# First product of the first expert layer: one float32 product replaced by three single pass products on split operands

## The chip, the core and the metric

The kernel runs on one core of a Trainium2 chip. The metric is the device time of one execution in microseconds (us); the time before is 2693.89 us, the median of 3 runs (2690.0 to 2704.63).

## The reference, cut to what matters

The program is two layers of a graph network, each followed by a mixing block and by an expert layer. The change touches only the first expert layer, which sends each of 3125 rows to two of eight experts:

```python
x = x + _L0_ffn_ref(_layernorm(x)[None], gate_w, gate_b, W1, b1, W2, b2)[0]
# gate: softmax over 8 experts, the two largest are kept and weigh the outputs
# expert e: gelu(x @ W1[e] + b1[e]) @ W2[e] + b2[e]
# x: 3125 x 256;  W1: 8 x 256 x 512;  W2: 8 x 512 x 256;  all float32
```

## The kernel before, in words

**Units.** The pairs of row and chosen expert are sorted by expert and cut into `NUN` = 32 units of `UT` = 256 rows, and all 32 are always run. A unit belongs to one expert. Its hidden width of 512 is `MT` = 4 parts of 128 columns, its input width of 256 is `H` = 2 halves of 128.

**GpSimd** gathers the 256 rows of a unit from DRAM into `xtok` (two indirect transfers, L1095); it issues those of unit u once TensorE has turned unit u-2 (`xg_T`).

**TensorE** turns the rows with four transposes (`x_turn`, L1631). `expert_up(u, f)` (L1642) makes part f of the hidden layer: two plain float32 products, one for each half, of a 128 x 128 block of W1 by 128 x 256 turned rows, into one of the two banks of `pb`, which alternate by f. `expert_down(u, f)` (L1653) makes four products more with the activated part: two row tiles, each 256 columns wide, that add over f into the unit's output banks. The order is written out: in step n = 4u + f, first the *next* step's `expert_up`, then, where f is 2, `x_turn(u + 2)`, then `expert_down(u, f)`. So around the end of unit u the order is up(u+1, 0), down(u, 3), up(u+1, 1), down(u+1, 0), up(u+1, 2), down(u+1, 1), up(u+1, 3), x_turn(u+3), down(u+1, 2), up(u+2, 0), down(u+1, 3).

`expert_up(u, f)` waits for the turned rows (`xg_up`), for the unit's W1 (`uw_ld`), and for a free bank (`gf_done`, counted by ScalarE's gelu two parts earlier). `expert_down(u, f)` waits for the gelu of its part.

**ScalarE** runs one instruction for each part, the gelu out of `pb` into `hid` (L2211), as soon as `up_ps` says that the part is there.

**VectorE** copies the turned rows out of PSUM into `xtT` (`x_keep(u)`, L3260), adds the second bias to the output in two halves (`keep_y(u)`, L3272), and in units 8 to 14 also does work for the next layer after that unit's `x_keep` (L3279 to L3291, `split` at L2594). Its order in iteration u is `keep_y(u-1)`, `x_keep(u+2)`, then that extra work.

**SyncE** issues the transfers in order: for unit u it waits for each half of `keep_y(u)` (`yo_go`), stores it (L879), and then loads the W1 of unit u+3 (512 KB, `up_weights`, L871) into `e1`, which has three buffers. Behind the load for unit 3 it issues once some 25 loads for the next layer (L863). The loads for units 0 to 2 are issued ahead of the stage.

`hi_lo_products` (L628) is the helper that the other products of this kernel use: for two operands that are each held as an upper and a lower part in the type `R32` (fp32r), it issues three products into one bank, upper by upper, upper by lower, lower by upper.

Of the kernel before, what the change touches and what calls it, by code (L numbers as in the profile page):

```python
# [18 lines left out]
F32 = mybir.dt.float32  # L19
R32 = mybir.dt.float32r  # L20
I32 = mybir.dt.int32
ALU = mybir.AluOpType
ACT = mybir.ActivationFunctionType
AX = mybir.AxisListType

P = 128
D = 256
H = D // P
# [4 lines left out]
NG = NT // GT  # L33
# [59 lines left out]
NL = 4  # L93
# [5 lines left out]
MT = 4  # L99
# [23 lines left out]
F_MOE = NL * F_LAYER  # L123
NUN = 32
UT = 2 * P
# [33 lines left out]
def build(nc, ctx, a, out):  # L159
# [3 lines left out]
    def sb(name, shape, dt=F32, scope=ctx):  # L163
        return scope.enter_context(nc.sbuf_tensor(name, shape, dt))
# [78 lines left out]
    pb = ctx.enter_context(nc.psum_tensor("pb", [P, 2, 512], F32))  # L243
    pt = ctx.enter_context(nc.psum_tensor("pt", [P, 2, 512], F32))
# [120 lines left out]
    s6m = ExitStack()  # L365
    e1 = sb("e1", [P, 3, H, MT * P], F32, s6m)
    e2 = sb("e2", [P, NE, MT, D], F32, s6m)
    hid = sb("hid", [P, MT, UT], F32, s6m)
    hn2 = sb("hn2", [TP, GT, D], F32, s6m)
    xtT = sb("xtT", [P, 2, H, UT], F32, s6m)  # L370
    be6 = sb("be6", [P, NE, D], F32, s6m)
    xtok = sb("xtok", [P, 4, D], F32, s6m)
    yo = sb("yo", [P, 2, D], F32, s6m)
# [18 lines left out]
    ohb = sb("ohb", [P, 2, 2, GT, P], R32, s6m)  # L392
    oha = sb("oha", [TP, 2, 2, GT, 2 * NUN], R32, s6m)
    cc = sb("cc", [TP, NT, NE], F32, s6m)
    s6m.close()
    s6 = ExitStack()
    xT = [sb(f"xT{k}", [P, NG, H, GT * TS], R32, s6) for k in range(2)]
# [9 lines left out]
    s7k = ExitStack()  # L407
# [4 lines left out]
    s7k = ExitStack()  # L412
# [7 lines left out]
    s7k = ExitStack()  # L420
# [10 lines left out]
    s7k = ExitStack()  # L431
    aw = sb("aw", [P, H, D], F32, s7k)
    awx = [sb(f"awx{k}", [P, H, D], R32, s7k) for k in range(2)]
    s7k.close()
    kv = sb("kv", [TP, GT * 2 * H, P + 4], F32, s7)
    kvm = sb("kvm", [TP, GT, 2 * AH], F32, s7)
    wmean = sb("wmean", [P, H, AH, 2], F32, s7)
    s7k = ExitStack()
    trow1 = sb("trow1", [TP, GT, 2, D], R32, s7k)
    s7k.close()  # L440
    s7k = ExitStack()
    kvq = sb("kvq", [TP, GT, 2, D], F32, s7k)
    s7k.close()
    mw = [sb(f"mw{k}", [P, 2 * H, D], R32, s7) for k in range(2)]
    mw_end = sb("mw_end", [P, GT * 2 * D - 4 * H * D], F32, s7)
# [125 lines left out]
    s = {}  # L571
# [17 lines left out]
    past = {}  # L589
    for new, old, value in (("e_ld0", "wq_ld", 128), ("e_ld1", "bo_ld", 128), ("e_ld2", "wvo_ld", 128), ("e_ld3", "sm_ld", 320),  # L590
                            ("row2_st0", "row_st", 32 * NG + 16), ("row2_st1", "x_ld", 32), ("x_ld1", "p7_ld", 0), ("x_ld2", "p9_ld", 0),
                            ("x_ld3", "f_ld0", 0), ("x_ld4", "f_ld1", 0), ("be6_ld", "w_ld", 48),
                            ("z_add", "tn_T", NL), ("z_ve", "cx_ps", NL), ("z_nr", "cx_go", NL), ("hot_w", "bq_ps", NL), ("b1_go", "bq_ev", NL),
                            ("tab_go", "tn_go", NL), ("acc1_0", "ta_go", NL), ("xg_ld0", "gat0", 16 * GC * NCG), ("xg_ld1", "gat1", 16 * GC * NCG),
                            ("xg_T", "n_T", 3 * NG * NL), ("xg_up", "n_hi", 3 * NG * NL),
                            ("yo_go", "m_add", 3 * NG * NL), ("uw_ld0", "msg_st0", 16 * NCG), ("uw_ld1", "msg_st1", 16 * NCG), ("uw_ld2", "msg_ld0", 8 * NCG), ("yo_st0", "w1_ld", 48), ("yo_st1", "w2_ld", 64),
                            ("rw5", "gat0", 16 * GC * NCG + 16 * NUN), ("rw6", "gat1", 16 * GC * NCG + 16 * NUN), ("ch_used", "bc_ps", NL * NG),
                            ("cg_ld0", "rw0", 0), ("cg_ld1", "rw1", 0), ("cg_ld2", "rw2", 0), ("cg_ld3", "rw3", 0),
                            ("cg_used", "d_add", GT * NL * NG), ("tr_hi", "q_hi", 3 * NG * NL)):
        s[new], past[new] = s[old], value  # L600
# [27 lines left out]
    def hi_lo_products(ps, lhs, rhs, first=True, last=True):  # L628

        for n, (l, r) in enumerate(((0, 0), (0, 1), (1, 0))):  # L630
            mm = nc.tensor.matmul(ps, lhs(l), rhs(r), start=first and n == 0, stop=last and n == 2)  # L631
        return mm
# [78 lines left out]
    def _(sp):  # L711
# [155 lines left out]
        def up_weights(u):  # L867

            if u >= 3:
                sp.wait_ge(s["up_ps"], F_MOE + (u - 2) * MT)  # L870
            sp.dma_start(e1[:, u % 3, :, :], a["L0_ffn_W1"][expert_of(experts, u)].rearrange("o (h p) n -> p (o h) n", p=P)  # L871
                         ).then_inc(s[f"uw_ld{u % 3}"], 16)

# [295 lines left out]
    def _(pe):  # L1169
# [32 lines left out]
        for w in range(2):  # L1202
            for h in range(H):
                last = nc.tensor.matmul(pb[:, 1, 8 + (w * H + h) * MH:8 + (w * H + h + 1) * MH],
                                        wfr[:, w, h * P:(h + 1) * P], attT[:, :], start=True, stop=True)
# [29 lines left out]
        for t in range(NT):  # L1235
# [4 lines left out]
            for h in range(H):  # L1240
                last = hi_lo_products(pa[0:TP, t % 3, 0:TW], lambda l: hT[l][:, h, t % GT, 0:TP], lambda r: wcat[r][:, h, :], h == 0, h == H - 1)
# [305 lines left out]
        for n in range(NCG):  # L1547
            b = n % 2
            pe.wait_ge(s["msg_one"], n + 1)
            for q in range(PR):  # L1550
# [4 lines left out]
                for c in (2 * q, 2 * q + 1):  # L1555
                    last = nc.tensor.matmul(wbank[q][0:MF + 1, 0:(MH + 1) * W], msg[:, b, c, 0:MF + 1],  # L1556
                                            ohx[:, b, c].rearrange("p k w -> p (k w)"), start=c == 2 * q, stop=c == 2 * q + 1)
                last.then_inc(s["win_ps"], 1)
        with pe.If(rest_flag(pe) == 1):
            pe.wait_ge(s["win_used"], NPR)  # L1560
            with pe.Fori(0, NCG * NW) as w:
                for c in range(CG):
# [4 lines left out]
                                     start=c == 0, stop=c == CG - 1).then_inc(s["ra_mm"], 1)  # L1567
# [48 lines left out]
        for g in range(NG):  # L1616
            pe.wait_ge(s["hot_w"], past["hot_w"] + (g + 1) * GT)
            for k in range(2):
                for j in range(GT):
                    last = nc.tensor.matmul(pg[:, 0, 0:2 * NUN], hot_b(g)[0:TP, k, j, :], oha[:, g % 2, k, j, :],  # L1620
                                            start=g == 0 and k == 0 and j == 0, stop=g == NG - 1 and k == 1 and j == GT - 1)
# [13 lines left out]
        def expert_up(u, f):  # L1635

            F = F_MOE + u * MT + f
            pe.wait_ge(s["xg_up"], past["xg_up"] + u + 1)
            pe.wait_ge(s[f"uw_ld{u % 3}"], past[f"uw_ld{u % 3}"] + 16 * (u // 3 + 1))
            pe.wait_ge(s["gf_done"], F + 1)  # L1640
            for k in range(H):
                last = nc.tensor.matmul(pb[:, f % 2, 0:UT],  # L1642
                                        e1[:, u % 3, k, f * P:(f + 1) * P], xtT[:, u % 2, k, :], start=k == 0, stop=k == H - 1)
            last.then_inc(s["up_ps"], 1)

        def expert_down(u, f):
# [29 lines left out]
        for n in range(NUN * MT):  # L1676
            u, f = divmod(n, MT)
# [36 lines left out]
        with pe.If(rest_flag(pe) == 1):  # L1714
            with pe.Fori(0, NU * NT) as w:
                for c in range(UC):
                    pe.wait_ge(s["rb_oh"], w * UC + (c + 1))
                    for k in range(2):
                        last = nc.tensor.matmul(pb[0:TP, 0, 0:D], ohs1[:, 0:TP], x_rows[:, 0, c, k * D:(k + 1) * D],
                                                start=c == 0 and k == 0, stop=c == UC - 1 and k == 1)  # L1720
# [42 lines left out]
        for h in range(H):  # L1763
            for k in range(H):
                last = nc.tensor.transpose(pt[:, h, k * P:(k + 1) * P], rwf[:, k, h * P:(h + 1) * P], ident[:, :])
# [180 lines left out]
    def _(act):  # L1946
# [252 lines left out]
        for g in range(NG):  # L2199
            act.wait_ge(s["dve_go"], 9 + RR + g)  # L2200
            for j in range(GT):
                nc.scalar.mul(oha[:, g % 2, :, j, :], oha[:, g % 2, :, j, :].bitcast(F32), idf[:, g * GT + j:g * GT + j + 1]).then_inc(s["hot_w"], 1)
        nc.scalar.activation(hid[:, 0, 0:1], ones[:, 0:1], ACT.Gelu).then_inc(s["act_go"], 1)
        act.wait_ge(s["act_go"], ACT_GO + 1)
        act.wait_ge(s["b1_go"], past["b1_go"] + 1)
        for u in range(NUN):
            for f in range(MT):
                F = F_MOE + u * MT + f
                act.wait_ge(s["up_ps"], F + 1)
                act.wait_ge(s["act_used"], F + 1)  # L2210
                nc.scalar.activation(hid[:, f, :], pb[:, f % 2, 0:UT], ACT.Gelu, bias=b1u[:, u, f:f + 1]).then_inc(s["gf_done"], 1)  # L2211
        act.nop().then_inc(s["f_hi"], NUN * MT)
        act.wait_ge(s["yo_go"], past["yo_go"] + 2 * NUN)
        act.wait_ge(s["y_ps"], Y_EXP + 2 * NUN)
# [164 lines left out]
    def _(dve):  # L2379
        me = Tally(s["dve_w"])  # L2380
# [864 lines left out]
        dve.wait_ge(s["pe_go"], 11 + RR)  # L3245
        dve.wait_ge(s["tab_go"], past["tab_go"] + 1)
        nc.vector.tensor_copy(tabi[:, :], pg[:, 0, 0:2 * NUN]).then_inc(s["tab_go"], 1)
        for f in range(MT):
            me.link(dve, nc.vector.tensor_tensor(hits, own, b1r[:, :, f].unsqueeze(1).to_broadcast(by_unit), ALU.mult))
            me.link(dve, nc.vector.tensor_reduce(b1u[:, :, f], hits, AX.X, ALU.add))  # L3250
# [4 lines left out]
        def x_keep(u):  # L3255

            dve.wait_ge(s["xg_T"], past["xg_T"] + u + 1)
            if u >= 2:
                dve.wait_ge(s["up_ps"], F_MOE + (u - 1) * MT)
            nc.vector.tensor_copy(xtT[:, u % 2], pt[:, u % 2, :].rearrange("p (k n) -> p k n", k=H)).then_inc(s["xg_up"], 1)  # L3260

        def keep_y(u):

# [33 lines left out]
                split([w[:, h, k, :].rearrange("p (a c) -> p a c", c=AD) for w in kvw], w3[:, :, (k + 1) * AD:(k + 2) * AD])  # L3297

        x_keep(0)
        x_keep(1)  # L3300
        dve.wait_ge(s["pe_go"], 12 + RR)
        me.link(dve, nc.vector.tensor_copy(bnp[:, :, :, :].rearrange("p n k (e h) -> p (n k) e h", h=H),
# [2 lines left out]
        for u in range(NUN):  # L3305
            if u:
                keep_y(u - 1)
            if u + 2 < NUN:
                x_keep(u + 2)
            if u == 8:  # L3310
                dve.wait_ge(s["p7_ld"], 32 + 16 * 25)
                centre_bias()
            if u in (9, 10):
                centre_weights(u - 9)
            if u in (11, 12):
                split_weights(u - 11)
            if u in (13, 14):
                split([w[:, u - 13, :] for w in awx], aw[:, u - 13, :])
# [221 lines left out]
        for h in range(H):  # L3540
            at = slice(h * P, (h + 1) * P)
# [170 lines left out]
```

## Time and profile before

| what | value |
|---|---|
| median of 3 runs | 2693.89 us |
| the profiled execution's own time | 2691.82 us |
| its span | 2690.1 us |
| mean granted TensorE clock | 0.936 |
| TensorE busy (PE) | 2428.9 us (90%) |
| VectorE (DVE), ScalarE (ACT), GpSimd (POOL) busy | 1738.7, 1352.7, 1244.5 us |
| L1642 in the chain that ended last | 4% of the span |

PE is TensorE, PEld its weight loads, SPq SyncE's queue of transfers. A time in a timeline is counted from the start of the span. The profiled execution took 1.7 us more than its span. A plain float32 product has two records in the trace, so the 256 products of L1642 are 512 records. The granted clock is 1.00 at 2.4 GHz and 0.50 at 1.2 GHz.

### The profile page before, as it was taken

What the parts mean: (1) busy time and instruction counts of PE and PEld (TensorE: products, weight loads), DVE (VectorE), ACT (ScalarE), POOL (GpSimd) and SP (SyncE); (2) the same over time, 40 slices, a digit from 0 to 9 for tenths busy, and PEclk for the clock granted to TensorE, in tenths of its full rate; (3) what the DMA queues carried; (4) which work ended last, traced back from release to release, by engine and by line L of the source; (5) the groups of instructions that cost most, each with busy time, mean ns of one, the idle gap of its engine ahead of it and who ended that gap; (6) DMA issues with size and microseconds to landing.
All of it is one profiled execution on the core that took longest, in us unless ns stands there. A gap on an engine that the chain in (4) does not pass through costs nothing. (4 is left out here: it accounts for less than half of the span.)

```text
span 2690.1 us, 46341 instructions
## 1 busy us (share of the span) xinstructions
PE 2428.9 (90%) x16026; PEld 2242.4 (83%) x16026; DVE 1738.7 (65%) x4274; ACT 1352.7 (50%) x2913; POOL 1244.5 (46%) x1402
## 2 busy tenths in 40 slices
PE   6888999899989998997999699966888999999998
PEld 6778998899988997996668688855778799998998
DVE  6666877678767776764656523246876677677565
ACT  4334656466545655555553322233234366665687
POOL 1323454245524551564876232245767377776000
PEclk9789999999999999999997599977989699999899
DMA  5211112111121111124223354536666076775011
GB/s 119 67 39 40 40 43 76 32 40 43 43 66 38 44 46 48 45 58 101 79 84 91 106 169 144 144 111 179 199 194 193 17 215 200 219 220 177 24 36 32
DMA packets 150284, 259.75 MB, mean 97 GB/s; under 512 B 35713, under 2 KB 95884, under 8 KB 149926
## 3 DMA queue, kind: packets, MB, share of 16 engines
q0 software_dynamic: 49632, 145.61, 19.9%
q1 hardware_dynamic: 100422, 111.17, 13.7%
q8 instruction: 132, 2.16, 0.3%
q14 instruction: 98, 0.80, 0.1%
HBM read 219.88 MB, written 36.82 MB: 95 GB/s over the span
## 5 line engine op out<-in xcount | busy, mean ns | idle before, releaser
L974 POOL DMA_INDIRECT gat<-table,srcT x400 | 414.2, 1036 | 352.9 <-DVE m L2820 230.3
L1129 POOL DMA_INDIRECT x_rows<-table,srcT x392 | 402.2, 1026 | 176.9 <-issue 122.7
L631 PE MATMUL pa<-w,act 128*125 128x256 f32 x2400 | 359.2, 288 | 13.0 <-DVE act L2579 12.8
L631 PE MATMUL pb<-hT,w 128*128 128x378 f32 (+1 forms) x1920 | 337.2, 312 | 1.8 <-DVE hT L2655 1.0
L631 PEld LDWEIGHTS pa<-w,act 128*125 128x125 f32 x2400 | 314.6, 187 | 17.7 <-DVE act L2579 17.6
L631 PEld LDWEIGHTS pb<-hT,w 128*128 128x128 f32 x1920 | 287.7, 190 | 4.1 <-DVE hT L2655 1.8
L2278 ACT ACTIVATE gf<-pb,bne 128x378 f32<-128x378 f32 (+1 forms) x320 | 193.9, 606 | 154.9 <-PE pb L631 143.5
L2579 DVE TENSOR_TENSOR act<-gf,act 128x378 fp32r<-128x378 f32 (+1 forms) x320 | 153.8, 483 | 106.7 <-ACT act L1996 104.9
L1993 ACT ACTIVATE gf<-pb,b1s 128x378 f32<-128x378 f32 (+1 forms) x320 | 165.6, 517 | 108.2 <-PE pb L631 98.3
L631 PE MATMUL pb<-xT,fw 128*128 128x378 f32 (+1 forms) x960 | 158.8, 316 | 0.0
L1996 ACT ACTIVATE act<-gf 128x378 fp32r<-128x378 f32 (+1 forms) x320 | 149.8, 468 | 10.1
L2211 ACT ACTIVATE hid<-pb,b1u 128x256 f32<-128x256 f32 x128 | 60.6, 473 | 185.0 <-PE pb L1642 185.0
L631 PE MATMUL pb<-act,fw 128*128 128x378 f32 (+1 forms) x960 | 153.4, 309 | 0.0
L3555 DVE TENSOR_TENSOR act<-gf,act 128x378 fp32r<-128x378 f32 (+1 forms) x180 | 87.8, 488 | 101.3 <-ACT act L2282 100.6
L1095 POOL DMA_INDIRECT xtok<-table,tabi x64 | 61.4, 959 | 190.2 <-PE pt L1631 139.7
L631 PEld LDWEIGHTS pb<-xT,fw 128*128 128x128 f32 x960 | 146.1, 196 | 1.4 <-issue 1.3
L631 PEld LDWEIGHTS pb<-act,fw 128*128 128x128 f32 x960 | 141.7, 190 | 0.0
L2178 ACT ACTIVATE ohx<-ohx,ex 128x48 f32<-128x48 f32 x400 | 94.4, 321 | 84.3 <-DVE ohx L3018 84.3
L1642 PE MATMUL pb<-xtT,e 128*128 128x256 f32 x512 | 132.9, 382 | 2.3 <-DVE xtT L3260 2.3
L1730 PE MATMUL pg<-x_rows,oh 128*125 128x256 f32 x632 | 105.1, 294 | 27.4 <-DMA x_rows<-table,srcT 17.8
L1052 POOL TENSOR_TENSOR ohx<-ohx,ex 128x576 f32<-128x576 f32 x80 | 110.0, 1396 | 35.5 <-DVE ohx L3018 35.2
L1556 PE MATMUL pa<-ohx,msg 128*65 128x240 f32 x480 | 106.5, 372 | 15.7 <-POOL ohx L1052 12.6
(513 smaller groups left out, 5602.5 us busy)
## 6 DMA issues: line engine op xcount, KB each, us to landing
e<-in_L_ffn_W_dram SPq DMA_DIRECT2D x40, 512.0 KB, 4.1
spill<-m SPq DMA_DIRECT2D x80, 170.0 KB, 1.9
msg<-spill SPq DMA_DIRECT2D x40, 340.0 KB, 2.9
yslots<-yo SPq DMA_DIRECT2D x64, 128.0 KB, 2.0
fraw<-in_L_ffn_W_dram SPq DMA_DIRECT2D x32, 256.0 KB
w1r<-in_L_mix_W_dram SPq DMA_DIRECT2D x7, 1024.0 KB, 5.0
gat<-table,srcT POOLq DMA_INDIRECT x400
x_rows<-table,srcT POOLq DMA_INDIRECT x392, 3.7
```

What stands on the lines that cost most here:

```text
L631: mm = nc.tensor.matmul(ps, lhs(l), rhs(r), start=first and n == 0, stop=last and n == 2)
L974: pool.indirect_dma_start(out=gat[:, i % 2, c, :], out_offset=None, in_=table0, in_offset=bass.IndirectOffsetOnAxis(ap=srcT[:, i * GC + c: ...
L1052: nc.gpsimd.tensor_tensor(ohx[:, n % 2, at, 0:MH - 1, :], ohx[:, n % 2, at, MH:MH + 1, :].to_broadcast([P, k, MH - 1, W]), ex[:, cols, 0:M ...
L1129: pool.indirect_dma_start(out=x_rows[:, n % UB, c, :].bitcast(F32), out_offset=None, in_=table1, in_offset=bass.IndirectOffsetOnAxis(ap=sr ...
L1556: last = nc.tensor.matmul(wbank[q][0:MF + 1, 0:(MH + 1) * W], msg[:, b, c, 0:MF + 1], ohx[:, b, c].rearrange("p k w -> p (k w)"), start=c ...
L1642: last = nc.tensor.matmul(pb[:, f % 2, 0:UT], e1[:, u % 3, k, f * P:(f + 1) * P], xtT[:, u % 2, k, :], start=k == 0, stop=k == H - 1)
L1730: last = nc.tensor.matmul(to, oh1[:, n % UB, c, :], x_rows[:, n % UB, c, k * D:(k + 1) * D], start=c == 0 and k == 0, stop=c == UG - 1 and ...
L1993: nc.scalar.activation(gf[:, f % 2, 0:n], pb[:, f % 2, 0:n], func, bias=bias, scale=scale).then_inc(s["gf_done"], 1)
L1996: nc.scalar.activation(act_[0][:, f % 4, 0:n], gf[:, f % 2, 0:n], ACT.Copy).then_inc(s["f_hi"], 1)
L2178: last = nc.scalar.mul(ohx[:, b, c, MH - 1, :], ohx[:, b, c, MH, :], ex[:, n * CG + c, MH - 1:MH])
L2278: nc.scalar.activation(gf[:, f % 2, 0:n], pb[:, f % 2, 0:n], func, bias=bias, scale=scale).then_inc(s["gf_done"], 1)
L2579: nc.vector.tensor_tensor(act_[1][:, f % 4, 0:n], gf[:, f % 2, 0:n], act_[0][:, f % 4, 0:n], ALU.subtract).then_inc(s["f_lo"], 1)
```

## The change

The first product of every unit takes its two operands in two parts each and goes through `hi_lo_products`. `e1s[0]` and `e1s[1]` are the upper and lower parts of W1, with two buffers each; `xtT[0]` and `xtT[1]` those of the turned rows. ScalarE makes the upper part of W1 (`up_upper`), VectorE the lower (`up_lower`) and both parts of the rows. `us_hi` and `us_lo` are the two counts.

```diff
     for f in range(MT) of expert_up(u, f), TensorE:
-            pe.wait_ge(s[f"uw_ld{u % 3}"], past[f"uw_ld{u % 3}"] + 16 * (u // 3 + 1))
+            pe.wait_ge(s["us_lo"], past["us_lo"] + u * MT + f + 1)
             pe.wait_ge(s["gf_done"], F + 1)
             for k in range(H):
-                last = nc.tensor.matmul(pb[:, f % 2, 0:UT],
-                                        e1[:, u % 3, k, f * P:(f + 1) * P], xtT[:, u % 2, k, :], start=k == 0, stop=k == H - 1)
+                last = hi_lo_products(pb[:, f % 2, 0:UT], lambda l: e1s[l][:, u % 2, k, f * P:(f + 1) * P],
+                                      lambda r: xtT[r][:, u % 2, k, :], k == 0, k == H - 1)
     up_weights(u), SyncE:
             if u >= 3:
-                sp.wait_ge(s["up_ps"], F_MOE + (u - 2) * MT)
+                sp.wait_ge(s["us_lo"], past["us_lo"] + (u - 2) * MT)
     ScalarE:
+        def up_upper(u, f):
+            if f == 0:
+                act.wait_ge(s[f"uw_ld{u % 3}"], past[f"uw_ld{u % 3}"] + 16 * (u // 3 + 1))
+            at = slice(f * P, (f + 1) * P)
+            nc.scalar.activation(e1s[0][:, u % 2, :, at], e1[:, u % 3, :, at], ACT.Copy).then_inc(s["us_hi"], 1)
+        for u in range(2):
+            for f in range(MT):
+                up_upper(u, f)
         for u in range(NUN):
             for f in range(MT):
                 act.wait_ge(s["up_ps"], F + 1)
                 act.wait_ge(s["act_used"], F + 1)
                 nc.scalar.activation(hid[:, f, :], pb[:, f % 2, 0:UT], ACT.Gelu, bias=b1u[:, u, f:f + 1]).then_inc(s["gf_done"], 1)
+                if u + 2 < NUN:
+                    up_upper(u + 2, f)
     VectorE:
+        def up_lower(u, f):
+            dve.wait_ge(s["us_hi"], past["us_hi"] + u * MT + f + 1)
+            at = slice(f * P, (f + 1) * P)
+            nc.vector.tensor_tensor(e1s[1][:, u % 2, :, at], e1[:, u % 3, :, at], e1s[0][:, u % 2, :, at], ALU.subtract).then_inc(s["us_lo"], 1)
+        for f in range(MT):            # ahead of the sums of b1u
+            up_lower(0, f)
     x_keep(u):
-            nc.vector.tensor_copy(xtT[:, u % 2], pt[:, u % 2, :].rearrange("p (k n) -> p k n", k=H)).then_inc(s["xg_up"], 1)
+            me.link(dve, nc.vector.tensor_copy(xtT[0][:, u % 2], turned))
+            nc.vector.tensor_tensor(xtT[1][:, u % 2], turned, xtT[0][:, u % 2], ALU.subtract).then_inc(s["xg_up"], 1)
     iteration u of the loop over units:
             if u:
                 keep_y(u - 1)
             if u + 2 < NUN:
+                for f in range(MT):
+                    up_lower(u + 2, f)
                 x_keep(u + 2)
```

`up_lower(1, f)` for the four parts stands between `x_keep(0)` and `x_keep(1)`.

## Rows read from the trace of the kernel before

**Rows 1.** The page's groups: line, engine, shapes, count, busy us and mean ns, idle before.

```profile
L1642 PE MATMUL pb<-xtT,e 128*128 128x256 f32 x512 | 132.9, 382 | 2.3 <-DVE xtT L3260 2.3
L2211 ACT ACTIVATE hid<-pb,b1u 128x256 f32<-128x256 f32 x128 | 60.6, 473 | 185.0 <-PE pb L1642 185.0
```

**Rows 2.** Busy time by stretch: us, then PE, PEld, DVE, ACT, POOL, clock, DMA share, GB/s.

```profile
1541.50:1779.00 237.50, 236.73 (x1150) 207.79 (x1150) 56.56 (x118) 60.59 (x128) 61.59 (x60) 0.99 0.47 142
```

**Rows 3.** Timeline of one unit: start, us, engine, line; weight loads of TensorE mark its pace.

```profile
1641.06 0.84 PEld L1642 LDWEIGHTS pb<-xtT,e 128*128 128x128 f32 x4
...
1648.41 0.84 PEld L1642 LDWEIGHTS pb<-xtT,e 128*128 128x128 f32 x4
...
1649.27 0.84 PEld L1653 LDWEIGHTS pa<-e,hid 128*128 128x128 f32 x4
```

**Rows 4.** Timeline of TensorE: single pass products at clock 1.00, then at 0.50.

```profile
2168.19 1.58 PE L631 MATMUL pa<-fw,actb 128*125 128x256 f32 x12
2169.61 0.40 PE L1730 MATMUL pg<-x_rows,oh 128*125 128x256 f32 x2
...
2513.42 2.92 PE L631 MATMUL pb<-xT,fw 128*128 128x252 f32 x12
2516.14 3.06 PE L631 MATMUL pb<-act,fw 128*128 128x378 f32 x12
```

**Rows 5.** Groups by shape: making upper and lower parts on ScalarE and VectorE.

```profile
L1996 ACT ACTIVATE act<-gf 128x252 fp32r<-128x252 f32 x160 | 66.4, 415 | 5.1
L2579 DVE TENSOR_TENSOR act<-gf,act 128x252 fp32r<-128x252 f32 x160 | 65.9, 417 | 73.4 <-ACT act L1996 72.8
L2644 DVE TENSOR_TENSOR nT<-pt,nT 128x500 fp32r<-128x500 f32 x40 | 27.0, 676 | 11.1 <-ACT nT L2021 10.8
```

**Rows 6.** Timeline, end of the same unit: output additions, stores, load of W1.

```profile
1648.50 0.42 DVE L3272 TENSOR_TENSOR yo<-pa,be 128x256 f32<-128x256 f32 x1 [0.92 <-PE pa L1653]
...
1648.95 0.80 SPq L879 DMA_DIRECT2D yslots<-yo  x2
...
1649.93 0.39 SPq L871 DMA_DIRECT2D e<-in_L_ffn_W_dram  x1
```

**Rows 7.** Line L871, 1600 to 1700 us: issue of the load to its landing.

```profile
DMA to landing us min/median/max: 3.6/3.7/4.3
```

**Rows 8.** Waits of SyncE in the stage: us in total, times, longest.

```profile
SPq L879 <- DVE yo L3272: 201.0, 31, 28.2
```

**Rows 9.** Timeline of SyncE: loads for units 3 and 4.

```profile
1553.48 0.39 SPq L871 DMA_DIRECT2D e<-in_L_ffn_W_dram  x1
...
1566.92 1.05 SPq L879 DMA_DIRECT2D yslots<-yo  x2
1568.15 0.40 SPq L871 DMA_DIRECT2D e<-in_L_ffn_W_dram  x1
```

**Rows 10.** Timeline of VectorE: work for the next layer ahead of an output addition.

```profile
1616.84 0.69 DVE L3260 COPY xtT<-pt 128x512 f32<-128x512 f32 x1 [4.22 <-PE pt L1631]
...
1619.32 0.41 DVE L3272 TENSOR_TENSOR yo<-pa,be 128x256 f32<-128x256 f32 x1
```

**Rows 11.** Timeline of TensorE: first products after long idle times, in brackets.

```profile
534.04 0.35 PE L1432 MATMUL pa<-b2x,minus 128*125 128x256 f32 x1 [2.85 <-DVE z L2679]
...
815.29 0.55 PE L1432 MATMUL pa<-b2x,minus 128*125 128x256 f32 x1 [2.86 <-DVE z L2679]
...
1249.40 1.69 PE L631 MATMUL pa<-w,act 128*125 128x256 f32 x12 [3.02 <-DVE act L2579]
```

**Rows 12.** Busy time by stretch, around those idle times.

```profile
535.00:540.00 5.00, 5.00 (x29) 4.55 (x27) 2.37 (x10) 1.15 (x3) 1.95 (x3) 0.68 0.13 31
...
815.00:820.00 5.00, 4.71 (x18) 4.37 (x19) 3.10 (x13) 0.03 (x1) 2.89 (x4) 0.50 0.18 45
820.00:825.00 5.00, 4.83 (x33) 4.33 (x31) 3.07 (x7) 3.75 (x9) 0.84 (x1) 0.85 0.05 17
...
1250.00:1255.00 5.00, 2.31 (x18) 1.83 (x17) 3.01 (x9) 3.35 (x3) 3.32 (x1) 1.00 0.49 149
```

More of the change, by code:

```diff
@@ L369, in build @@
     hn2 = sb("hn2", [TP, GT, D], F32, s6m)
-    xtT = sb("xtT", [P, 2, H, UT], F32, s6m)
+    xtT = [sb("xtT", [P, 2, H, UT], R32, s6m)]
     be6 = sb("be6", [P, NE, D], F32, s6m)
@@ L394, in build @@
     cc = sb("cc", [TP, NT, NE], F32, s6m)
+    e1s = [sb("e1s0", [P, 2, H, MT * P], R32, s6m)]
     s6m.close()
@@ L433, in build @@
     awx = [sb(f"awx{k}", [P, H, D], R32, s7k) for k in range(2)]
+    xtT.append(sb("xtT1", [P, 2, H, UT], R32, s7k))
     s7k.close()
@@ L442, in build @@
     kvq = sb("kvq", [TP, GT, 2, D], F32, s7k)
+    s7k.close()
+    s7k = ExitStack()
+    e1s.append(sb("e1s1", [P, 2, H, MT * P], R32, s7k))
     s7k.close()
@@ L592, in build @@
                             ("x_ld3", "f_ld0", 0), ("x_ld4", "f_ld1", 0), ("be6_ld", "w_ld", 48),
-                            ("z_add", "tn_T", NL), ("z_ve", "cx_ps", NL), ("z_nr", "cx_go", NL), ("hot_w", "bq_ps", NL), ("b1_go", "bq_ev", NL),
+                            ("z_add", "tn_T", NL), ("z_ve", "cx_ps", NL), ("z_nr", "cx_go", NL), ("hot_w", "bq_ps", NL), ("b1_go", "bq_ev", NL), ("us_hi", "bq_go", NL), ("us_lo", "km_go", NL * NG),
                             ("tab_go", "tn_go", NL), ("acc1_0", "ta_go", NL), ("xg_ld0", "gat0", 16 * GC * NCG), ("xg_ld1", "gat1", 16 * GC * NCG),
@@ L3259, in x_keep @@
                 dve.wait_ge(s["up_ps"], F_MOE + (u - 1) * MT)
-            nc.vector.tensor_copy(xtT[:, u % 2], pt[:, u % 2, :].rearrange("p (k n) -> p k n", k=H)).then_inc(s["xg_up"], 1)
+            turned = pt[:, u % 2, :].rearrange("p (k n) -> p k n", k=H)
+            me.link(dve, nc.vector.tensor_copy(xtT[0][:, u % 2], turned))
+            nc.vector.tensor_tensor(xtT[1][:, u % 2], turned, xtT[0][:, u % 2], ALU.subtract).then_inc(s["xg_up"], 1)
         def keep_y(u):
@@ L3299, in _ @@
         x_keep(0)
+        for f in range(MT):
+            up_lower(1, f)
         x_keep(1)
@@ L3308, in _ @@
             if u + 2 < NUN:
+                for f in range(MT):
+                    up_lower(u + 2, f)
                 x_keep(u + 2)
```

## The prediction

> **What bounds the kernel now.** I read the page's groups first. The product that is to be replaced waited 2.3 us in all, while the gelu behind it waited 185.0 us for it and works 473 ns a piece [rows 1]. The busy time of the stretch says the same: TensorE works 236.73 of 237.50 us at clock 0.99, VectorE 56.56 and ScalarE 60.59 [rows 2]. So this stage is bound by TensorE's own pace, and its length goes into the span one for one: GpSimd's collection of the results waits for the last stored unit, and the next layer's products stand behind it.
>
> The timeline gives the pace. A unit goes from 1641.06 to 1648.41, 7.35 us; the first product's part takes 1649.27 - 1648.41 = 0.86 us, the second's, with as many records of the same width, the same [rows 3]. Eight such parts are 6.88 us, and the four transposes get the other 0.47. 32 units are 235.2 us.
>
> Then I looked at what feeds the stage, since the change moves the first reader of W1. The load of W1 for unit u+3 is issued behind the output of unit u: down(u, 3) leaves TensorE at 1648.41, the additions start at 1648.50, the stores go out from 1648.95, the load from 1649.93 [rows 6], and it lands 3.7 us after its issue (3.6 to 4.3) [rows 7]. That is 1.52 + 3.7 = 5.2 us after the unit's end. SyncE spends 201.0 us waiting for those additions [rows 8], so nothing but them sets when the load goes. Before the change this is hidden well: the first reader of the tile is up(u+3, 0), almost two units (some 14 us) after the end of unit u.
>
> **The change, part by part.**
>
> *The products.* Six single pass products take the place of two float32 ones. Twelve of 256 columns take 2169.61 - 2168.19 = 1.42 us at full clock, 0.118 us each [rows 4]; these have weights 125 wide instead of 128, and I take the same. Six are 0.71 us, so a part saves 0.15 us, a unit 0.60 (7.35 becomes 6.75), and all 128 parts 19 us, if TensorE still bounds the stage.
>
> *ScalarE's copies.* 128 copies of 128 x 256. The nearest row is 415 ns for 252 columns [rows 5]; I take 0.43. With the gelu's 0.47 that is 0.90 us in a part of 6.75 / 4 = 1.69 us: as work it fits. VectorE gets 128 subtractions of 0.42 and a subtraction out of PSUM for each unit of about 0.69 (676 ns for 500 columns [rows 5]), some 76 us in all, beside 56.56: that fits too.
>
> *Where the copies stand.* ScalarE works in order, and the copy for unit u+2 stands behind the gelu of unit u. In unit u+1 the program has gelu(u+1, 0), upper(u+3, 0), gelu(u+1, 1), and so on, and upper(u+3, 0) waits for the load of unit u+3. But up(u+1, 0) stands ahead of down(u, 3) on TensorE, so gelu(u+1, 0) is done near the end of unit u, when that load has not even been issued. ScalarE then stands for the whole way: addition, two stores, issue, landing. Queued behind the copy are the gelus 1 to 3 of unit u+1; down(u+1, 1) waits for gelu(u+1, 1), and the output of unit u+1, which frees the next load, waits for down(u+1, 3). It is a closed loop with no slack that could be used up once: every unit pays. The waits on SyncE (`us_lo` for `up_ps`) do not matter, as the lower parts of unit u are long made.
>
> The loop, from the end of down(u, 3), in us: 1.52 to the issue and 3.7 to the landing [rows 6, 7]; 0.1 for ScalarE to wake (estimate, from the some 0.1 us between TensorE's end and the addition in [rows 6]); the copy 0.43; the gelu 0.47 [rows 1]; 0.1 for TensorE to wake. That is 6.32. Meanwhile TensorE has only up(u+1, 1), down(u+1, 0), up(u+1, 2) to do, 0.71 + 0.86 + 0.71 = 2.28, and idles 4.04 us. Then it has down(u+1, 1), up(u+1, 3), x_turn, down(u+1, 2), up(u+2, 0), down(u+1, 3): 0.86 + 0.71 + 0.47 + 0.86 + 0.71 + 0.86 = 4.47. The period is 6.32 + 4.47 = 10.79 us at full clock. It holds for the units in whose loop a load younger than the first three is copied: u+3 from 3 to 31, so 29 units (1 to 29). Units 0, 30 and 31 take 6.75.
>
> *The clock.* The new idle time of 4.04 us is longer than any in the trace with which I can compare, and it comes in each of 29 units. After idle times of 2.85 and 2.86 us [rows 11] the granted clock is 0.68 over 5 us, and 0.50 and 0.85 over 10 us [rows 12]. With levels of 1.00 and 0.50 that is 2 x 0.32 x 5 = 3.2 us and 2 x (0.50 + 0.15) x 5 = 6.5 us at 1.2 GHz, a loss of 1.6 and 3.25 us of work. After one of 3.02 us [rows 11] the next 5 us were at 1.00 [rows 12]. At 0.50 products take twice as long: twelve of 252 columns take 2516.14 - 2513.42 = 2.72 us, 0.227 each [rows 4]. Bounds for a unit: 0 (it stays high), and all of the 4.47 us at half clock, so 4.47 more. I take 1.6, from the nearer two of the three rows, since 4.04 us is longer than all of them.
>
> The Trainium skill speaks against this change here: "TensorE: Matmul & The Clock Gate", section "HAM oscillation — how this bites in real kernels", tells of a loop whose waits for a transfer lower the clock anew in each turn, so that every burst starts slow. By that rule the loss recurs in each of the 29 units; by [rows 12] alone it comes after two idle times of three. The sum above takes it in each, and would be 15 us less with two of three.
>
> *The start.* Eight copies (3.5 us) run on ScalarE while TensorE still waits for the gathered rows; VectorE's four subtractions (1.7 us) fall in its own idle time ahead of the first copy of turned rows. Only the one subtraction of x_keep(0) is on the path: +0.7, with bounds of 0 and 4.
>
> *SyncE's other loads.* Behind the load for unit 3 it issues the next layer's loads until 1566.92, and the load for unit 4 goes at 1568.15, 14.67 us after that for unit 3 [rows 9]. A period of 12.4 asks for it after 12.4, so unit 2 waits 2.3 us more, and their traffic may delay a landing by as much: +4, bounds 0 and 10.
>
> *VectorE's other work.* In units 8 to 14 work of 0.7 to 2 us stands between x_keep and the output addition (from 1616.84 + 0.69 to 1619.32 in unit 9 [rows 10]). In the new order x_keep(u+3) ends about when the addition is due: gelu(u+1, 3) at 8.1 in the loop, copy to 9.0, subtraction to 9.4, x_keep of 1.4 to 10.8. So this work, hidden today, delays the store and the load behind it; seven units with some 10 us in all, of which the slower clock hides half: +5, bounds 0 and 10.
>
> **Sum.** Period 10.79 + 1.6 = 12.4 us. 29 x 12.4 + 3 x 6.75 = 359.6 + 20.3 = 379.9, against 235.2: +144.7. With 0.7, 4 and 5 it is +154. The profiled execution took 2691.8 us, so 2846; it lies 2 us below the median of the runs shown, well inside the uncertainty here.
>
> **The rivals.**
>
> *Same loop, clock stays high.* 29 x 10.79 + 20.3 = 333.2, +98; with 0.7, 4 and 7 (less slack on VectorE) +110: 2802. For it: the idle time of 3.02 us after which the clock stayed [rows 12]. Against it: the other two, and the length of 4 us.
>
> *Same loop, half clock throughout the burst.* Period 6.32 + 2 x 4.47 = 15.3; TensorE's 4.6 us of hidden work still fit the wait. 29 x 15.3 + 20.3 = 464, +229, with 5 of the rest 2926. For it: 6.5 us at half clock after the second idle time [rows 12]. Against it: a burst at half clock is unbroken work of 13 us, and elsewhere the clock came back within such a one.
>
> *The other side: the load is there in time.* If the copy found W1 landed, nothing would stand, and the stage would be 19 us shorter, less 0.7: 2673. The place is ScalarE's wait ahead of upper(u+3, 0), the price 0.60 us a unit gained, and it decides once the load lands ahead of gelu(u+1, 0), that is at the end of unit u. That asks for a load issued 3.7 us sooner, while it stands behind the output of unit u in SyncE's order, and SyncE is waiting for just that [rows 8]. Only a misreading of that order leads here. A tie, the stall just eating the gain, would need a stall of 0.6 us a unit; nothing near that is in the rows.
>
> **How the numbers follow.** The loop with a clock loss of one such time (2846) has 0.65; with the clock high (2802) 0.17; with half clock (2926) 0.13; the other side (2673) 0.04; a tie 0.01. Faster and slower mean by over 0.5%, about 13 us, which is what a measurement of this kernel can tell. So faster 0.04, same 0.01, slower 0.95. The range takes in both clock cases: 2790 to 2925.
>
> **What the changed profile would show.** In the stage: ScalarE waits at the copy of f = 0 for the transfer of W1, 29 times about 4 us; TensorE idles about 4 us a unit, released by the gelu, between up(u+1, 2) and down(u+1, 1); loads of W1 about 12.4 us apart instead of 7.35; granted clock between 0.7 and 0.9; a part of six products 0.71 us where the clock is high. Units 30 and 31 at about 6.8 us. Outside the stage nothing changes. The prediction is wrong if the load is issued or lands ahead of the unit's end, if gelus pass the waiting copy, or if the period is nearer to 8 than to 12.

## The result and the profile after

| | before | after |
|---|---|---|
| median of the runs | 2694.39 us (4 runs) | 2856.27 us (4 runs, 2855.34 to 2864.57) |
| span of the profiled execution | 2690.1 us | 2853.3 us |
| granted clock, mean | 0.936 | 0.918 |

The ratio is 1.0597, with a 95% interval of 1.0575 to 1.0619. That is 162 us slower; the forecast was 2846 us, with a range of 2790 to 2925.

First the load of W1 on SyncE and the first copy behind it on ScalarE, at a place where the granted clock is high (timeline of the kernel after; start, us, engine, line; in brackets the idle time and its releaser). The counterparts are [rows 6] and [rows 3].

```profile
1769.38 0.89 PEld L636 LDWEIGHTS pb<-xtT,e1s 128*128 128x128 f32 x6
1769.47 0.42 DVE L3300 TENSOR_TENSOR yo<-pa,be 128x256 f32<-128x256 f32 x1
1769.92 0.80 SPq L884 DMA_DIRECT2D yslots<-yo  x2
1770.90 0.39 SPq L876 DMA_DIRECT2D e<-in_L_ffn_W_dram  x1
1774.39 0.42 ACT L2215 ACTIVATE e1s<-e 128x256 fp32r<-128x256 f32 x1 [4.99 <-DMA e<-in_L_ffn_W_dram]
1774.71 0.46 ACT L2227 ACTIVATE hid<-pb,b1u 128x256 f32<-128x256 f32 x1
1775.30 0.73 PEld L1658 LDWEIGHTS pa<-e,hid 128*128 128x128 f32 x4 [3.47 <-issue]
...
1779.65 0.89 PEld L636 LDWEIGHTS pb<-xtT,e1s 128*128 128x128 f32 x6
```

Read it as the loop. The unit ends at 1769.38, where TensorE takes up the part behind down(u, 3). The load goes at 1770.90 (1.52 later), the copy starts when it has landed (3.49 after the issue), the gelu stands behind the copy, TensorE starts again 0.91 after the copy's start, and needs 4.35 to the unit's end at 1779.65. That is 10.27 us, where the step had 10.79 and the unit of before 7.35.

The waits of the stage in the kernel after (us in total, times, longest us): both new ones occur 29 times, once for each unit that was named.

```profile
ACT e1s L2215 <- DMA e<-in_L_ffn_W_dram: 167.7, 29, 7.5
...
PE pa L1658 <- ACT hid L2227: 117.9, 29, 5.8
```

TensorE's idle time of 117.9 / 29 = 4.1 us was forecast as 4.04; at full clock it is 3.27, as around 1775, and longer in units whose load goes or lands later. ScalarE's wait is 5.8 us each time, not the "about 4" of the forecast, whose own terms give 1.52 + 3.7 = 5.2 from the unit's end. Its 167.7 us cost nothing by themselves; what costs is the gelu queued behind.

Most units are slower than 10.27. In the unit below, unit 9, the clock was low at first (timeline of the kernel after, ScalarE's waiting copy and the weight loads of TensorE; then busy time by stretch, where the clock is the third value from the end):

```profile
1659.90 0.42 ACT L2215 ACTIVATE e1s<-e 128x256 fp32r<-128x256 f32 x1 [6.72 <-DMA e<-in_L_ffn_W_dram]
...
1660.81 0.50 PEld L1658 LDWEIGHTS pa<-e,hid 128*128 128x128 f32 x2 [5.20 <-issue]
1661.40 0.76 PEld L1658 LDWEIGHTS pg<-e,hid 128*128 128x128 f32 x2
1662.25 1.61 PEld L636 LDWEIGHTS pb<-xtT,e1s 128*128 128x128 f32 x6
1663.81 0.63 PEld L1636 LDWEIGHTS pt<-ident,xtok 128*128 128x128 f32 x4
1664.40 0.30 PEld L1658 LDWEIGHTS pa<-e,hid 128*128 128x128 f32 x2
...
1665.16 0.88 PEld L636 LDWEIGHTS pb<-xtT,e1s 128*128 128x128 f32 x6
...
1666.30 0.41 PEld L1658 LDWEIGHTS pg<-e,hid 128*128 128x128 f32 x2
1666.73 0.88 PEld L636 LDWEIGHTS pb<-xtT,e1s 128*128 128x128 f32 x6
```

```profile
1660.00:1665.00 5.00, 4.19 (x17) 3.77 (x18) 1.28 (x3) 2.43 (x7) 0.05 (x1) 0.66 0.01 3
1665.00:1670.00 5.00, 4.40 (x29) 3.93 (x27) 4.13 (x9) 0.47 (x1) 1.85 (x2) 1.00 0.21 65
```

The first group of six single pass products stretches over 1.61 us instead of 0.89; from 1664.4 on the pace is that of full clock. The copy starts at 1659.90, and the unit ends at 1666.73, 6.83 us later; where the clock is high, as above, it is 1779.65 - 1774.39 = 5.26. No transfer and no addition lies between these two moments, only TensorE's work and ScalarE's gelus and copies, so this distance measures the clock: over 28 units it is 7.00 us on average, 5.25 in three of them and 6.6 to 8.2 in the others. The busy time of the steady stretch (PE, PEld, DVE, ACT, POOL, then clock, DMA share, GB/s) has the mean clock, against 0.99 in [rows 2]:

```profile
1570.00:1910.00 340.00, 231.46 (x1161) 207.44 (x1161) 109.80 (x236) 80.70 (x215) 49.45 (x52) 0.83 0.29 85
```

From the first of the 29 waiting copies (1560.30) to the last (1917.09) there are 28 periods of 12.74 us on average. The next layer's first transposes start at 1958.98 instead of 1801.00: 158.0 of the 163.2 us of span are there when the stage is over. The other 5.2 are in the part behind it, which the change does not touch; its clock is 0.90 after and 0.91 before.

### The profile page after: what moved, and what is told of

Read it like the earlier page. It is cut to its first block and busy times, and to the rows that moved or that the text cites. A ratio compares the mean times of both kernels' runs of the same rounds, so it can differ in the third digit from the quotient of the medians.

```text
span 2853.3 us, 47141 instructions
## 1 busy us (share of the span) xinstructions
PE 2474.7 (87%) x16282; PEld 2291.1 (80%) x16282; DVE 1811.6 (63%) x4434; ACT 1389.2 (49%) x3041; POOL 1237.0 (43%) x1402
## 5 line engine op out<-in xcount | busy, mean ns | idle before, releaser
L1658 PE MATMUL pa<-e,hid 128*128 x384 | 131.5, 459 | 117.9 <-ACT hid L2227 117.9
L3270 DVE TENSOR_TENSOR e1s<-e,e1s 128x256 fp32r<-128x256 f32 x128 | 53.7, 425 | 236.4 <-ACT e1s L2215 236.4
L1658 PEld LDWEIGHTS pa<-e,hid 128*128 128x128 f32 x384 | 76.8, 229 | 129.6 <-issue 123.8
L636 PE MATMUL pb<-xtT,e1s 128*128 128x256 f32 x768 | 157.7, 348 | 4.0 <-DVE xtT L3288 4.0
L636 PEld LDWEIGHTS pb<-xtT,e1s 128*128 128x128 f32 x768 | 129.1, 222 | 14.8 <-DVE xtT L3288 4.2
```

What stands on the lines that cost most here:

```text
L1658: mm = nc.tensor.matmul(y_banks[u % 2][i][:, 0:D], hid[:, f, i * P:(i + 1) * P], e2[:, expert_of(experts, u), f, :].rearrange("p o d -> p ...
```

## The experiments

Each kernel ran beside the kernel before on the same chip, so the ratios are compared. A gain given in us from two ratios is their difference times 2694. Averages over a kernel's units are from one traced execution.

**Loads two units ahead.** SyncE's order moves, nothing else.

```diff
-        for u in range(3):
+        for u in range(5):
             up_weights(u)
 ...
-            if u + 3 < NUN:
-                up_weights(u + 3)
+            if u + 5 < NUN:
+                up_weights(u + 5)
```

> The changed kernel, but W1 is loaded two units sooner: five loads ahead of the loop, and behind the output of unit u the load of unit u+5, which takes the buffer of unit u+2, whose lower part is made by then. Theory (the stall is ScalarE's wait for a load issued too late, and nothing else is lost): no wait of ScalarE for W1 but perhaps one near unit 4 behind the next layer's loads; TensorE bounds the stage at 7.35 - 0.60 = 6.75 us a unit; 2694 - 19 = 2675 us, between 2668 and 2685. Rival (the copies, subtractions or single pass products themselves cost the time): it stays above 2800.

Measured: 2680.17 us, ratio 0.9925 (0.9911 to 0.9938), so 20 us below the kernel before, and 181 us below the changed kernel by the ratios. ScalarE waits for W1 once, 1.9 us. The stage is TensorE's again (timeline, weight loads; then busy time of the stage):

```profile
1650.59 0.89 PEld L636 LDWEIGHTS pb<-xtT,e1s 128*128 128x128 f32 x6
1651.40 0.73 PEld L1658 LDWEIGHTS pa<-e,hid 128*128 128x128 f32 x4
1652.16 0.88 PEld L636 LDWEIGHTS pb<-xtT,e1s 128*128 128x128 f32 x6
```

```profile
1541.00:1757.00 216.00, 215.56 (x1402) 201.69 (x1400) 122.00 (x270) 97.22 (x248) 60.37 (x59) 1.00 0.52 152
```

A first and a second product take 1652.16 - 1650.59 = 1.57 us together, which is the 0.71 + 0.86 of the forecast, against 1.72 before. All copies and subtractions of the change are in this kernel: the rival that blames the added work is out. This is also a version that beats both kernels.

**Copies one unit later.** The loads stay where they are.

```diff
-        for u in range(2):
-            for f in range(MT):
-                up_upper(u, f)
+        for f in range(MT):
+            up_upper(0, f)
 ...
-                if u + 2 < NUN:
-                    up_upper(u + 2, f)
+                if u + 1 < NUN:
+                    up_upper(u + 1, f)
```

VectorE's `up_lower` moves in the same way, from u + 2 to u + 1.

> The changed kernel with its loads where they are, but ScalarE and VectorE split W1 of unit u+1 during unit u instead of that of unit u+2. Theory: the copy asks for the load a unit later, 6.75 us behind the unit's end against the 5.3 that issue and landing take, so the loop is gone; only unit 4's load, issued behind the next layer's loads, is waited for, some 10 us once: 2685 us, between 2672 and 2700. Rival (the cost lies in the work added): above 2800, as for the changed kernel.

Measured: 2689.33 us, ratio 0.9957 (0.9941 to 0.9974), 12 us below the kernel before. ScalarE waits for W1 12.6 us in 7 units. So the stall goes whether the load comes sooner or its reader later: what made it was the distance between the two, not either's place.

**Plain product, copies one unit later.** As the last kernel, but the first product is the float32 one from `e1` and the upper part of the rows; the lower parts are made and not read.

> As the kernel with copies one unit later (ratio 0.9957 to the kernel before), but the first product is again one plain float32 product a half, from the loaded W1 and the upper part of the rows: copies, subtractions and waits are all there, and the lower parts are made and not read. Theory (added work on ScalarE and VectorE is free where nothing waits for it, and the gain is TensorE's alone): 1.000 with a bound of 1.003 for the start and unit 4's load. Rival (the added work costs something too): 1.004 or more, and then the products gain more than 11 us in the other kernel.

Measured: ratio 1.0031 (1.0015 to 1.0047), 2701.48 us. It lies at the bound given, some 8 us above the kernel before, and that is found in two places: TensorE once waits 5.2 us for the gelu behind unit 4's load, and the start is 2.1 us later. In the steady stretch the loads are 7.35 us apart, as before. The added work is free there; between this kernel and the one before it lie 0.74% or 20 us, which is the products' gain of 19. So the rival is right in part: the interval reaches its 1.004, the products gain more than 11 us, and the added work does cost some 8 us, at the start and at unit 4's load. SyncE's wait ahead of a load is again `up_ps` in this kernel and in the next one, as in the kernel before.

**Plain product in the changed kernel.** The stall is kept, the single pass products are not.

```diff
-                last = hi_lo_products(pb[:, f % 2, 0:UT], lambda l: e1s[l][:, u % 2, k, f * P:(f + 1) * P],
-                                      lambda r: xtT[r][:, u % 2, k, :], k == 0, k == H - 1)
+                last = nc.tensor.matmul(pb[:, f % 2, 0:UT], e1[:, u % 3, k, f * P:(f + 1) * P],
+                                        xtT[0][:, u % 2, k, :].bitcast(F32), start=k == 0, stop=k == H - 1)
```

> The copies, subtractions and waits of the changed kernel stay; the first product is again one plain float32 product a half, from the loaded W1 and the upper part of the rows (so the lower parts are made and not read). Theory (the stall alone makes the loss): the part behind the stall has two first products of 0.86 instead of 0.71, so the period is 0.3 us longer at equal clock, 29 x 0.3 + 3 x 0.6 = 10 us: 2866 us, between 2850 and 2885. Rival (single pass products are what lowers the clock or costs the time): near 2694.

Measured: 2865.45 us, ratio 1.0603 (1.0582 to 1.0624); the mean period is 13.18 us against 12.74. With the copies cleared above, the loss is the stall's. The products' kind changes it by little.

**Idle time filled.** TensorE works through the gap.

```diff
+            if f == 1 and 1 <= u <= NUN - 3:
+                for _ in range(18):
+                    nc.tensor.matmul(pt[:, u % 2, 0:P], ones[:, :], ones[:, :], start=True, stop=True)
             expert_down(u, f)
```

> The changed kernel with 18 plain float32 products of 128 columns (36 records, 3.9 us at full clock) written into a free bank in TensorE's idle time, ahead of down(u, 1) of units 1 to 29. Theory (the changed kernel's mean period of 12.8 us is 10.3 to 10.8 of the loop and 2 to 2.5 of lower clock): the clock stays at 1.00, the period falls to 10.3 to 10.8, and the time by 29 x 2.2 = 64 us, to about 2790 (2775 to 2805), with more work on TensorE than before. Rival (the clock costs nothing, since the wait for W1 hides it): 2856 or more.

Measured: 2820.87 us, ratio 1.045 (1.0432 to 1.0468): 40 us below the changed kernel, not 64. The direction holds, and the clock is 1.00 all the way, with TensorE busy for 303.69 of 320 us:

```profile
1570.00:1890.00 320.00, 303.69 (x2214) 288.01 (x2213) 115.77 (x247) 85.17 (x226) 49.25 (x52) 1.00 0.32 91
```

From the start of the copy to the unit's end it is now 5.32 us on average, against 7.00. The mean period is 11.53 us, not 10.3 to 10.8. The time from the load's issue to the start of the copy is 4.30 us on average here (3.96 in the changed kernel, 3.49 at the place shown above); that is 0.8 of the missing 1.2. Most of the rest is the work for the next layer, which stands ahead of the additions of units 8 to 14 and delays them by 10 us in all (timeline, unit 9): the addition of a unit that ended at 1655.53 starts at 1657.41.

```profile
1655.53 0.89 PEld L636 LDWEIGHTS pb<-xtT,e1s 128*128 128x128 f32 x6
1655.55 0.68 DVE L3319 TENSOR_REDUCE wmean<-qw 128x16 f32<-128x512 f32 x1
1656.26 0.17 DVE L3320 TENSOR_SCALAR wmean<-wmean 128x16 f32<-128x16 f32 x1
1656.47 0.69 DVE L3321 TENSOR_TENSOR qw<-qw,wmean 128x512 f32<-128x512 f32 x1
1657.20 0.29 DVE L3322 COPY rwf<-qw 128x256 f32<-128x256 f32 x1
1657.41 0.42 DVE L3303 TENSOR_TENSOR yo<-pa,be 128x256 f32<-128x256 f32 x1
```

**VectorE's other work in the wait.** The same work in the changed kernel, moved right behind `keep_y(u - 1)`.

> The changed kernel, but VectorE's work for the next layer in units 8 to 14 stands right behind keep_y(u-1), where VectorE waits for ScalarE's copy, instead of behind x_keep(u+2). Theory: in seven units the output addition and with it the load go out on time; 5 us less than the changed kernel (0 to 10): ratio to the kernel before 1.056 to 1.060. Rival (that work is hidden by the slower clock anyway): no change.

Measured: 2851.16 us, ratio 1.0584 (1.0566 to 1.0603). The interval overlaps that of the changed kernel: a gain of 3.5 us, or anything between none and some 11, so the times do not tell theory and rival apart. The traces say more. In the changed kernel unit 9 ends at 1666.73 (above), and its addition comes 1.8 us late, as it does in the filled kernel (timeline, VectorE and SyncE):

```profile
1666.07 0.69 DVE L3288 TENSOR_TENSOR xtT<-pt,xtT 128x512 fp32r<-128x512 f32 x1
1666.68 0.68 DVE L3316 TENSOR_REDUCE wmean<-qw 128x16 f32<-128x512 f32 x1
...
1668.54 0.41 DVE L3300 TENSOR_TENSOR yo<-pa,be 128x256 f32<-128x256 f32 x1
...
1669.96 0.39 SPq L876 DMA_DIRECT2D e<-in_L_ffn_W_dram  x1
```

So it is in units 8 to 12: their additions start 1.3 to 1.9 us after the unit's end, where 0.1 is usual, 8 us together. Those of units 13 and 14 are on time. The low clock hides little of that work. It comes ahead of the unit's last gelu and moves VectorE's split of the rows (L3288) back as far as the unit's end: here the split is done at 1666.76, in the unit shown at high clock at 1769.49, beside ends at 1666.73 and 1769.38. In the kernel of this experiment every addition starts 0.1 us after its unit's end. So the delay that the theory names is there and goes away, against the rival. But the traced execution, the slowest of the five, took 7.32 us from copy to unit's end instead of 7.00, 9 us in all, and that ate the gain. Why the clock cost more there is not shown.

**Load ahead of the stores.** SyncE waits for both additions, then issues the load, then the stores.

```diff
         for u in range(NUN):
-            for i in range(2):
-                sp.wait_ge(s["yo_go"], past["yo_go"] + 2 * u + i + 1)
+            sp.wait_ge(s["yo_go"], past["yo_go"] + 2 * u + 2)
+            if u + 3 < NUN:
+                up_weights(u + 3)
+            for i in range(2):
                 sp.dma_start(yslots[(2 * u + i) * P:(2 * u + i + 1) * P, :], yo[:, i, :]).then_inc(s[f"yo_st{i}"], 16)
-            if u + 3 < NUN:
-                up_weights(u + 3)
```

> The changed kernel, but SyncE, once both halves of a unit's output are added, issues the load of W1 first and the two stores behind it, instead of the other way. Theory (the loop runs through SyncE's issue of the load): the load goes one store's issue and a wake sooner after the second addition, 0.5 to 0.6 us a unit (the first store's issue lies beside the second addition already), and may land sooner for standing ahead of 256 KB of stores in the queue, up to 0.5 us; 29 x 0.5 to 1.1: 15 to 32 us below the changed kernel (ratio to the kernel before 1.048 to 1.054). Rival (the wait is set by the transfer's own traffic or by the gathers, not by when it is issued): no change, 1.060.

Measured: 2847.78 us, ratio 1.0574 (1.0555 to 1.0593). About 6 us less than the changed kernel, with overlapping intervals, where 15 to 32 were expected: a miss. The timeline shows why:

```profile
1613.68 0.42 DVE L3300 TENSOR_TENSOR yo<-pg,be 128x256 f32<-128x256 f32 x1
...
1614.28 0.39 SPq L876 DMA_DIRECT2D e<-in_L_ffn_W_dram  x1
1614.72 0.94 SPq L886 DMA_DIRECT2D yslots<-yo  x2
...
1618.21 0.42 ACT L2215 ACTIVATE e1s<-e 128x256 fp32r<-128x256 f32 x1 [5.03 <-DMA e<-in_L_ffn_W_dram]
```

The load goes 0.60 us after the start of the second addition instead of 1.00 (1770.90 - 1769.90 in the changed kernel), but its copy starts 3.93 us after its issue instead of 3.49; over the 29 units it is 4.21 on average instead of 3.96. The transfer engines move less for 1.5 us and then are near full (busy by stretch; the last two columns are the share and GB/s):

```profile
1614.27:1615.77 1.50, 1.50 (x10) 1.24 (x9) 0.00 (x0) 0.00 (x0) 0.00 (x0) 1.00 0.38 101
1615.77:1618.27 2.50, 0.05 (x1) 0.00 (x0) 0.00 (x0) 0.06 (x1) 0.00 (x0) 1.00 0.90 295
```

295 GB/s over 2.5 us are 738 KB, more than the load's 512; the stores' 256 would fit as the rest, though the rows do not say whose bytes they are. In the old order the busiest stretch comes sooner and the engines are less full at the end, as the changed kernel's counterpart shows (issue at 1770.90):

```profile
1770.90:1772.40 1.50, 1.14 (x8) 0.89 (x7) 0.00 (x0) 0.00 (x0) 0.00 (x0) 1.00 0.79 250
1772.40:1774.40 2.00, 0.00 (x0) 0.00 (x0) 0.00 (x0) 0.01 (x1) 0.00 (x0) 1.00 0.63 239
```

**Stores after the landing.** The same kernel, in which SyncE waits for the load before it issues the stores.

```diff
             if u + 3 < NUN:
                 up_weights(u + 3)
+                sp.wait_ge(s[f"uw_ld{u % 3}"], past[f"uw_ld{u % 3}"] + 16 * (u // 3 + 2))
```

> The kernel with the load ahead of the stores, in which SyncE now also waits for the load to land before it issues the two stores. In the kernel without that wait the load went 0.4 us sooner after the unit's end and landed 0.4 us later after its issue. Theory (the 256 KB of stores then share the transfer engines with the load's own data): with the stores out of the way the load lands again 3.5 us after its issue, or sooner, so the period falls by 0.4 us or a little more, 29 x 0.4 = 12 us below the kernel without the wait: ratio to the kernel before 1.051 to 1.055. Rival (something else sets the landing, such as the gathers of rows issued just before): no change against it, 1.057.

Measured: 2830.8 us, ratio 1.0501 (1.0478 to 1.0524): 20 us below the kernel without the wait (12 were expected), 26 below the changed one. Issue to copy is 3.75 us on average over the 29 units, against 4.21 without the wait, and the mean period 11.99 against 12.62. A wait added to SyncE makes the kernel faster, since it keeps 256 KB out of the way of the one transfer that the loop hangs on. The stores were the cause of the miss. The period fell by 0.63 us, 0.46 of it between issue and copy. Another 0.23 lie between the copy and the unit's end (6.78 us on average instead of 7.01): six units ran it at full clock instead of two. Why is not shown. The wait also has a price: once, in unit 1, the load went 7.0 us after the addition instead of 3.5, behind the next layer's loads.

## Why the prediction was right, step by step

*The closed loop through ScalarE's order.* Right, and shown from three sides: undone by an earlier load, undone by a later reader, kept without the products. It is in 29 units, as counted.

*The period at full clock.* 10.27 against 10.79. The copy and gelu take 0.91 with TensorE's wake instead of 1.00 (copies of 407 ns that the gelu follows after 0.32 us), TensorE's part 4.35 instead of 4.47, and the 3.7 to the landing with 0.1 to wake was 3.49. That is 15 us less over 29 units.

*The landing over the whole stage.* Mis-sized the other way: I read its 3.7 us from the stretch between 1600 and 1700 us alone [rows 7]. From issue to copy the 29 units have 3.96 us on average, with 4.1 to 4.8 in many of the last ten. The kernel before had this too, 4.6 us in its last 25 us of loads, against 3.7 in the first. Against 3.49 it adds 0.47 us to a unit, 14 us in all, of which 4 belong to the first two waits (below) and 10 to the other 27.

*The clock.* The forecast took 1.6 us a unit, with bounds of 0 and 4.47. Measured from the start of the copy to the unit's end it is 7.00 - 5.25 = 1.75 us, 49 us over 28 units where 1.6 gives 45. The filled kernel, with the clock at 1.00, has 5.32 for the same distance, so it is the clock that takes it. The size rested on one of three rows and came out right; that the loss comes in nearly every turn is the part that held by its mechanism. By the Trainium skill, "TensorE: Matmul & The Clock Gate", section "HAM oscillation — how this bites in real kernels", the loss recurs in each turn. The trace agrees but for three units of 28, which ran the distance in 5.25 us, where two idle times of three would leave nine without loss. That the clock stays high and that it stays low throughout both fell as rivals; past unit 4 no two loads were more than 14.2 us apart, where the second asks for 15.3.

*The start.* +0.7 was forecast; the first product came 2.1 us later, counted from `tabi`. I had put VectorE's four subtractions into its idle time of 2.7 us. But that idle time is not a wait for rows, which would have absorbed them: it is 2.70 us before and 2.71 after, and moved back with the work ahead of it, so it is time of VectorE itself; by its place in the code, the reading of the units' expert numbers (argued from that, not tried).

*SyncE's other loads.* The load for unit 4 went 15.5 us after that for unit 3 (14.67 forecast), 0.9 us later behind its addition than the others, and the landings of these two were 2.4 and 1.5 us above the best: about 5 instead of 4.

*VectorE's other work.* +5 was forecast: ten, of which the slower clock hides half. The trace has 8 us of late additions in five units, so it hid little; what a kernel without this delay gains in time is 3.5 us and not clear of noise.

The sum of stage terms, 154, met 158. That it came so close is in part luck: the loop at full clock was 15 us shorter than forecast, while later landings (+10), the clock (+4), VectorE's work (+3), the start (+1.4) and SyncE's loads (+1) made up for it. The range's top of 2925 was meant to take in the half clock case, which the prediction itself puts at 2926.

*The other side.* The 19 us of gain that the products promise exist: 20 us were measured once the load was sooner.

## What to carry to other kernels

Before an instruction is put into an engine's order, compare the moment at which it will be reached with the moment at which its operand's transfer is issued; if the transfer is issued behind a result that is itself queued behind the new instruction, every turn of the loop pays the whole latency, and three buffers don't help. The new reader stood two units ahead of the old one while the load was left where it was: whoever moves the first reader of a tile has to move its load as well, far enough that it lands ahead of the new reader. And an idle time is cover only if what ends it is an outside event; look at whether it is a wait or the engine's own work.

## What the runs showed of the hardware

- An idle time of 3.2 to 5.8 us once in 12.7 us went with a mean granted clock of 0.83 while TensorE was busy 68% of the time; filling it with 18 products that nobody reads brought it to 1.00 over 320 us, and that kernel, with 29 x 18 products more, ran 40 us faster.
- A 512 KB load took 3.96 us on average over 29 units from issue to its reader's start where 256 KB of stores had been issued ahead of it, 4.21 where they were issued right behind it, and 3.75 where they were held back until it had landed. The last of these kernels ran 20 us faster than the second.
- For 128 x 256 columns, a first and a second product together take 1.57 us with three single pass products for each plain float32 one, against 1.72 (9% less); for the first product alone that is 0.71 against 0.86, 17% less.
